# Expert results added into DRAM row sums by the scatter itself, in place of a scatter, a read back and a weighed sum

**Profile.** The page is one execution under the profiler, slowest core; times in us unless marked ns, Lnnn a source line. Parts: engine busy times, 40 slices in busy tenths (PEclk is TensorE's granted clock), DMA queues, the critical chain, the costliest instruction groups (busy, mean ns, idle before and its releaser), DMA issues. The chain is left out here.

```text
span 642.6 us, 13513 instructions
## 1 busy us (share of the span) xinstructions
PE 480.6 (75%) x4367; PEld 361.3 (56%) x4429; DVE 390.0 (61%) x1071; ACT 293.7 (46%) x720; POOL 327.7 (51%) x429
## 2 busy tenths in 40 slices
PE   1969999985788784365657313999999999999910
PEld 1836776652454452254545203888888888888710
DVE  3434688998888984577677532544555555555427
ACT  0235586746799885554432001544444443343300
POOL 3519698855888786242455760344333344344410
PEclk9989999979899998777667555999999999999975
DMA  8824442210233231110110225111111111110039
GB/s 270 124 76 159 157 153 84 92 57 12 87 100 96 68 100 35 33 34 17 42 49 34 74 99 173 43 45 48 47 51 50 52 52 51 51 52 27 26 108 309
DMA packets 51012, 52.04 MB, mean 81 GB/s; under 512 B 21792, under 2 KB 39456, under 8 KB 50816
## 3 DMA queue, kind: packets, MB, share of 16 engines
q1 hardware_dynamic: 43168, 36.93, 19.6%
q0 software_dynamic: 3408, 9.34, 4.1%
q10 hardware_dynamic: 4368, 4.90, 2.2%
HBM read 38.54 MB, written 12.62 MB: 80 GB/s over the span
## 5 line engine op out<-in xcount | busy, mean ns | idle before, releaser
L1653 ACT ACTIVATE region<-ehp,aux 128x128 f32<-128x128 f32 x312 | 88.8, 368 | 117.4 <-PE ehp L1596 113.9
L1668 POOL CAST vaug<-region 128x512 bf16<-128x512 f32 x78 | 48.1, 616 | 138.2 <-ACT region L1653 138.2
L1596 PE MATMUL ehp<-aux,w1hi 128*128 128x128 bf16 x1248 | 110.1, 220 | 0.9 <-DVE aux L1698 0.5
L1596 PE MATMUL ehp<-aux,w1lo 128*128 128x128 bf16 x624 | 107.8, 220 | 0.0
L1596 PEld LDWEIGHTS ehp<-aux,w1hi 128*128 x1248 | 98.3, 99 | 5.8 <-DVE aux L1698 0.7
L1609 PE MATMUL eyp<-w2pair,vaug 128*128 x275 | 93.3, 379 | 0.0
L1612 PE MATMUL eyp<-w2pair,vaug 128*128 x312 | 78.7, 273 | 1.9
L1712 DVE TENSOR_TENSOR aux<-eyp,wstage 128x256 f32<-128x256 f32 x39 | 16.6, 425 | 74.6 <-PE eyp L1609 74.6
L1596 PEld LDWEIGHTS ehp<-aux,w1lo 128*128 x624 | 61.5, 99 | 0.0
L1705 DVE TENSOR_TENSOR vaug<-region,vaug 128x512 bf16<-128x512 f32 x78 | 50.2, 683 | 1.8 <-POOL vaug L1668 1.8
L771 ACT ACTIVATE w2pair<-argp,w2pair 128x128 f32<-128x128 f32 x128 | 36.3, 369 | 24.8 <-PE argp L593 24.6
(11 more groups left out here) (268 smaller groups left out, 1075.2 us busy)
## 6 DMA issues: line engine op xcount, KB each, us to landing
wstage<-in_wall SPq DMA_DIRECT2D x64, 256.0 KB, 2.6
aux<-row_buf SPq DMA_DIRECT2D x39, 129.0 KB, 2.1
x_all<-in_x SPq DMA_DIRECT2D x4, 512.0 KB, 9.5
w2pair<-in_ctxT ACTq DMA_DIRECT2D x2, 1024.0 KB, 12.1
vaug<-in_ctx SPq DMA_DIRECT2D x16, 128.0 KB, 4.0
aux<-in_ctxT SPq DMA_DIRECT2D x8, 256.0 KB, 2.7
out_x<-x_all SPq DMA_DIRECT2D x8, 256.0 KB, 4.4
w2pair<-in_w1T SPq DMA_DIRECT2D x2, 512.0 KB, 4.4
```

The costliest lines, as they stand in the source:

```text
L1596: last = pe.matmul(hp[:, j % 2, f, :], w1(cc * NF + f, part), xT[:, j % 2, cc, xpart, :], start=(cc == 0 and n == 0), stop=(cc == NC - 1 a ...
L1653: last = act.activation(hf[:, j % 2, f * BLK:(f + 1) * BLK], hp[:, j % 2, f, :], ACT.Gelu, bias=b1T[:, bass.ds(e * NF + f, 1)])
L1668: pool.tensor_copy(hhi[:, j % 3, n], hf[:, j % 2, n]).then_inc(hi_done, 1)
```

**Timings so far.**

- median of 3 runs: 644.94 us (642.57 to 645.04)
- the profiled execution's own time: 644.34 us
- its span, first to last instruction: 642.6 us
- busy share: PE, DVE, ACT, POOL: 75%, 61%, 46%, 51%
- expert stage, first product to last store issued: 396 to 616 us
- last stage: 621 to 643 us

**Task.**

```
gate_probs = softmax(x_n @ Wg + bg)                  # 8 experts
p, idx = top_k(gate_probs, 2);  p = p / sum(p)        # two weights per token
h = gelu(x_n @ W1[e] + b1[e])                         # 256 -> 1024
y = h @ W2[e] + b2[e]                                 # 1024 -> 256
out = x + sum over the two chosen experts of p * y
```

**Modification.**

- y_buf (one row for each token and expert) becomes `y_sum`: one row for each token, and one block of spare rows ahead of them. SyncE presets it in the attention stage: zeros to the spare rows, and, as each batch is attended, that batch of `x_all`, with nine transfers.
- META becomes 3: each routed row carries r = exp(m2 - m1) too. VectorE forms the difference for each of six groups in `choose`, ScalarE the exponential (`ratios`), and `scatter` waits for it. The weights `wgt` at the end of the routing go.
- `destination(j)` works out the weight of each row of the block (`gate_w`), six small operations in place of two; `result` multiplies `ys` by it, a third operation on 128x256 elements.
- `store(i)` adds into `y_sum` (`compute_op=ALU.add`) and waits for the store before it to have landed. The waits of `result` and `destination` are on the same stores as before, counted on one semaphore.
- The last stage goes. SyncE and ScalarE wait for the last store in the expert stage and each copy half of `y_sum` to the output, DRAM to DRAM, 1 MB each.

```diff
-META = 2
+META = 3
-        y_buf = nc.dram_tensor("y_buf", [NBLK * BLK + 2 * T, D], F32, kind="Internal").ap()
+        y_sum = nc.dram_tensor("y_sum", [BLK + T, D], F32, kind="Internal").ap()
...
                     sp.wait_ge(made, 1)
+                    sp.dma_start(y_sum[0:BLK, :], zeros[:, 0:D]).then_inc(x_out, 16)
+                    for b in range(B):
+                        sp.wait_ge(x_done, b + 1)
+                        sp.dma_start(y_sum[BLK + b * S:BLK + (b + 1) * S, :].rearrange("(t p) d -> p t d", p=P), x_all[:, tiles_of(b)]).then_inc(x_out, 16)
...
                         pool.wait_ge(slot_ready, g + 1)
+                        pool.wait_ge(ex_ready, g + 1)
...
+                    def ratios(g):
+                        t0, n = GROUPS[g]
+                        act.wait_ge(gap_ready, g + 1)
+                        act.activation(meta[:, 2, t0:t0 + n], gap[:, t0:t0 + n], ACT.Exp).then_inc(ex_ready, 1)
...
+                        if j in chosen_in and chosen_in[j] < first_late:
+                            ratios(chosen_in[j])
+                    for g in range(first_late, len(GROUPS)):
+                        ratios(g)
                     clear_tails(act, range(1, E, 2))
...
                         dve.tensor_tensor(Cb[:, tiles], A12[:, 0, 0:n], A12[:, 1, 0:n], ALU.add).then_inc(c_ready, 1)
+                        dve.tensor_tensor(gap[:, tiles], m2[:, tiles], m1[:, tiles], ALU.subtract).then_inc(gap_ready, 1)
...
-                    dve.wait_ge(ex_ready, 1)
-                    chain(dve.tensor_scalar(g1, e2, 1.0, None, ALU.add))
-                    chain(dve.reciprocal(wgt[0], g1))
-                    chain(dve.tensor_tensor(wgt[1], e2, wgt[0], ALU.mult))
...
+            def copy_out(eng, k):
+                eng.wait_ge(y_added, 16 * NBLK)
+                eng.dma_start(out[k * HT:(k + 1) * HT, :].rearrange("(a r) d -> a (r d)", a=P),
+                              y_sum[BLK + k * HT:BLK + (k + 1) * HT, :].rearrange("(a r) d -> a (r d)", a=P)).then_inc(stored[k], 16)
+                eng.wait_ge(stored[k], 16)
...
                         pool.wait_ge(ys_ready, i + 1)
-                        pool.indirect_dma_start(y_buf[:, :], bass.IndirectOffsetOnAxis(ap=y_at[:, i % NA:i % NA + 1], axis=0),
-                                                ys[:, i % NY], None).then_inc(y_out[i % NY], 16)
+                        if i:
+                            pool.wait_ge(y_added, 16 * i)
+                        pool.indirect_dma_start(y_sum[:, :], bass.IndirectOffsetOnAxis(ap=y_at[:, i % NA:i % NA + 1], axis=0),
+                                                ys[:, i % NY], None, compute_op=ALU.add).then_inc(y_added, 16)
...
-                            dve.wait_ge(y_out[(j - NA) % NY], 16 * ((j - NA) // NY + 1))
-                        chain(dve.tensor_scalar(side[:, v:v + 1], xg_f[:, j % NX, D + 1:D + 2], nth_e[:, j:j + 1], float(T), ALU.is_equal, ALU.mult))
-                        dve.scalar_tensor_tensor(y_at[:, v:v + 1], side[:, v:v + 1], xg_f[:, j % NX, D:D + 1], spare[:, j:j + 1], ALU.add,
-                                                 ALU.max).then_inc(at_ready, 1)
+                            dve.wait_ge(y_added, 16 * (j - NA + 1))
+                        row = xg_f[:, j % NX, D:D + META]
+                        dve.tensor_tensor(y_at[:, v], row[:, 0:1], spare, ALU.max)
+                        dve.tensor_scalar(second[:, v], row[:, 1:2], nth_e[:, j:j + 1], None, ALU.is_equal)
+                        chain(dve.tensor_scalar(ratio[:, v], row[:, 2:3], 1.0, None, ALU.add))
+                        dve.tensor_scalar(gate_w[:, v], row[:, 2:3], -1.0, second[:, v], ALU.add, ALU.mult).then_inc(at_ready, 1)
+                        chain(dve.reciprocal(share[:, v], ratio[:, v]))
+                        chain(dve.tensor_scalar(gate_w[:, v], gate_w[:, v], 1.0, share[:, v], ALU.add, ALU.mult))
...
-                        dve.tensor_tensor(ys[:, i % NY], yp[:, i % 2, D:2 * D], ys[:, i % NY], ALU.add).then_inc(ys_ready, 1)
+                        chain(dve.tensor_tensor(ys[:, i % NY], yp[:, i % 2, D:2 * D], ys[:, i % NY], ALU.add))
+                        dve.tensor_scalar(ys[:, i % NY], ys[:, i % NY], w, None, ALU.mult).then_inc(ys_ready, 1)
```

More of the change, by code:

```diff
@@ L175, in program @@
         zero_in = cx.enter_context(nc.semaphore("zero_in"))
+        x_out = cx.enter_context(nc.semaphore("x_out"))
         passed_gate = cx.enter_context(nc.semaphore("passed_gate"))
@@ L1043, in program @@
         space = Space(aux, wstage[:, :], region)
-        wgt = [space.cut(P, NT) for _ in range(2)]
         block_e = space.cut(P, NBLK, dt=I32)
@@ L1047, in program @@
         nth_e = space.cut(P, NBLK)
[L1048 removed]
+        spare = space.cut(P, 1)
         b1T = space.cut(P, E * NF)
@@ L1096, in program @@
             slot = space.cut(P, 2, NT, dt=I32)
-            m1, m2, gap, e2, g1 = (space.cut(P, NT) for _ in range(5))
+            m1, m2, gap = (space.cut(P, NT) for _ in range(3))
             meta = space.cut(P, META, NT)
@@ L1110, in program @@
             ENDS = B + 3
+            first_late = len(GROUPS) - 2
             def clear_tails(eng, experts):
-                eng.wait_ge(end_ready, 2)
+                eng.wait_ge(end_ready, 1)
                 for e in experts:
@@ L1172, in scatter @@
                                 pool.indirect_dma_start(row_buf[:, :], bass.IndirectOffsetOnAxis(ap=slot[:, kx, i:i + 1], axis=0),
-                                                        packed_b[:, TB * (b % NPK) + t, :], None).then_inc(moved[b % NPK], 16)
+                                                        packed_t[:, TB * (b % NPK) + t, :], None).then_inc(moved[b % NPK], 16)
                     def squared_roots(b):
@@ L1508, in program @@
             NX, NY, NA = 4, 3, 6
-            x_in, y_out = [sem(f"x_in{u}") for u in range(NX)], [sem(f"y_out{u}") for u in range(NY)]
+            x_in, y_added = [sem(f"x_in{u}") for u in range(NX)], sem("y_added")
+            stored = [sem("stored0"), sem("stored1")]
             space = Space(aux, vaug_flat, region, wstage[:, :])
@@ L1515, in program @@
             ys = space.cut(P, NY, D, pool=0)
-            side = space.cut(P, NA, pool=0)
+            second, ratio, share, gate_w = (space.cut(P, NA, pool=0) for _ in range(4))
             y_at = space.cut(P, NA, dt=I32, pool=0)
@@ L1547, in _ @@
                     sp.wait_ge(b_in, 16)
+                    copy_out(sp, 0)
                 @block.tensor
@@ L1657, in _ @@
                         gelu(j)
+                    copy_out(act, 1)
                 @block.gpsimd
                 def _(pool):
+                    pool.wait_ge(x_out, 16 * (B + 1))
                     def high(j):
@@ L1678, in _ @@
                             store(j - 3)
-                    for v in range(NY):
-                        pool.wait_ge(y_out[v], 16 * len(range(v, NBLK, NY)))
+                    pool.wait_ge(y_added, 16 * NBLK)
                 @block.vector
@@ L1724, in _ @@
                             evacuate(j + 2)
[L1727 to L1754, removed]
-                    xo = out.rearrange("(k p) d -> p k d", p=P)
-                    for g in range(NGR):
-                        sp.dma_start(yg[g][:, 0], yv[:, 0, g * GR:(g + 1) * GR, :]).then_inc(got[g], 16)
-                    for g in range(NGR):
-                        sp.wait_ge(done, g + 1)
-                        sp.dma_start(xo[:, g * GR:(g + 1) * GR, :], x_all[:, g * GR:(g + 1) * GR, :]).then_inc(stored, 16)
-                    sp.wait_ge(stored, 16 * NGR)
 _SHAPES = {"x": (T, D), "ctx": (T, D), "ctxT": (D, T), "ifwT": (3 * D, 2 * NH), "ifb": (P, 1), "outnorm": (D,),
```

23 lines of the change are left out of this document (11 added, 12 removed).

**Effect.** Run time went down by 1.3%.

The changed kernel takes 635.9 us (median of 4 runs, 635.75 to 636.88) against 644.99 on the same chip (642.57 to 646.11): ratio 0.9867, 95% interval 0.9837 to 0.9897. A repetition on another chip, with more runs (6 against 11), gave 636.66 against 642.06, ratio 0.9915 (0.9887 to 0.9943): 5.4 us gained there, 9.1 here. The forecast was 636 in 629 to 645. The profiled execution took 636.03, with a span of 634.3 us.

A forecast was written before the change was run, and what follows sets the result against it. PE bounds the expert loop, and the change attacks the 27.9 us after the last `ys`. Four chained stores from 608.07, the copy and small terms gave a 634.4 us span, plus 1.7 is 636.1; forecast 636, range 629 to 645.

The forecast's parts named there:

- The bound: Expert loop: PE-bound, busy 197.3 of 200 us; from the last `ys` to the end 27.9 us, which the change attacks.
- The cover in the loop: Expert loop: VectorE's added work (`destination` +0.55, `result` +0.46 us) hides in its waits and `low`'s room.
- L: Chain of adding stores: time from one store's issue to the next's, 3.5 us, between 2.5 and 4.6.
- my sum: Whole kernel: 608.07 + 4 x 3.5 + 0.1 + 11.5 + 0.2 + 0.5 = 634.4 us of span.
- X: End of kernel: DRAM to DRAM copy of 2.10 MB on two queues, 11.5 us, between 8.4 and 15.1.
- The signs: Marks expected in the profile after: iterations still 5.5 us, landings 3 to 4.5, last stores 3.5 apart, copy 11 to 12.
- The attention stage: Routing and attention: six differences of 0.09 us instead of one on VectorE, +0.5 us at most, charged in full.
- The hand-over of the stages: Between expert and last stage: 3.7 us (617.4 to 621.14), listed among what goes.
- The presets for nothing: Attention stage: nine presets, 2.2 MB on SyncE's queue, cost nothing at a DMA share of 0.28 or less.
- `scatter`'s wait for nothing: Routing: `scatter`'s wait for the exponentials costs nothing, as the slots need a PE round and four more operations.
- Rival 1: Expert loop: adding stores become its bound if L exceeds about 5.5; about 681 us at L = 6.5; chance within 0.15.
- VectorE's wait after the routing: At L1476: 6.99 us, releaser remote, unexplained; were it to move, the stage could end some 6 us earlier.

The follow-up runs named there:

- the plain chain: The changed kernel with plain scatters in place of adding ones, waits for one another kept: 631.55 us, ratio 0.9843.
- copy_in_pieces: The changed kernel with xT at its old alignment, stores ahead of casts, and each queue's copy cut into four of 256 KB: 635.66 us, ratio 0.9906.
- attention_half: The kernel before with only the change's attention half (presets, META of 3, differences, exponentials, GpSimd's wait): 643.46 us against 642.01, ratio 1.0025.
- merged_before: The kernel before with its last stage moved unchanged into the expert block, without the hand-over: 636.42 us against 641.31, ratio 0.9924.
- store_twice: The changed kernel with each store preceded by a plain scatter of the same rows into a scratch buffer, waited for: 736.33 us (one run).
- two_sums: The changed kernel with two sets of row sums taken in turn, two stores in flight, output copied from the first alone: 631.29 us, ratio 0.9836.
- after_again: The changed kernel unaltered, repeated on another chip as yardstick: 636.66 us against 642.06, ratio 0.9915.

**Why the prediction was right, point by point.**

- **The bound, right.** The loop is PE's, the end is where the time went. Iterations of 5.53 and PE at 98.6% say so.
- **The cover in the loop, right.** `destination` 0.89 us where I had 1.0, the third operation 0.36 where I had 0.42, VectorE's remaining idle time 1.46 where I had 1.4. One reading in it was badly put: 3.4 us is the time from the store's issue to the next cast (591.78 to 595.18). What I had missed costs PE 1.2 us in 39 iterations and isn't work at all, but the place of `xT`; I had put the loop's change at zero.
- **L, mis-sized.** I had 3.5 from a range of 2.5 to 4.6; it is 4.45, near the upper end, 4.3 as a mean over the four links. That is 3.2 us more at the end than in my sum (17.2 against 14.0). Two parts were short: the hand-over from a landing to the next issue is 0.65, not 0.1 (the plain chain has 0.7 too), and the landing is 3.8, not the 3.4 left of my 3.5. It is still below 2.4 + 2.1, but each of those two holds a fixed part, so no run shows whether reading and writing overlap, which I had counted on.
- **X, mis-sized.** I had 11.5 between 8.4 and 15.1; from issue to the end of the span it is 8.8 (625.5 to 634.3), close to the lower bound, in which each byte counts once; to the later landing it is 8.4, the bound itself. With 1.7 of it taken as fixed, 2.1 MB move at about 296 GB/s; that is an estimate, and copy_in_pieces shows 344 to 377 in the middle. The Trainium skill (DMA: Bandwidth & Descriptors, section Latency and other measured facts) has 207 to 214 GB/s in each direction for copies between DRAM tensors at row pitches of 512 KiB and of 4 MiB padded by 4 KiB, not for a contiguous one as here. The 2.0 fixed that I took with it stands in the Trainium skill (same page, section Anatomy of one DMA) for GpSimd's path, not for these queues. Together I had made them into 12.0; here the measurement decides: even with nothing taken as fixed, 2.1 MB in 8.8 us are 238 GB/s.
- **The two errors cancel**: +3.2 and -2.9 (11.5 + 0.2 against 8.8). The median within 0.1 us of the forecast is luck to that extent; the range, built from both pairs of bounds, is what the working supported.
- **A third pair cancels too.** The sum had +0.5 for the stages ahead of the end and nothing for the loop. In the profiled execution they were -1.3 and +1.5, and the -1.3 comes with the execution, not with the change. Without it the parts are 8.5 gained at the end, less 1.5 and 1.6: 5.4 us, about what the repetition measured. The forecast's 8.2 us of gain was near the first chip's 9.1, and too high by half for the second's 5.4.
- **The signs.** Of those that I had named, the iterations, PE's share, the landings (3.8) and VectorE's idle time came as said. The stores 3.5 apart (4.45), the copy of 11 to 12 us (8.4 to landing) and the first row load within 1 us of 392.5 (391.17) did not.
- **The attention stage, mis-sized.** +0.5 in my sum, 1.6 (0.8 to 2.5) by attention_half.
- **The hand-over of the stages, right in size, wrong in rank.** I listed its 3.7 us among what goes, and merged_before shows just that between the last store and the first read (2.5 against 6.2). What I didn't ask is what the change is worth beside it: merging the stages alone took 4.9 us off (0.9924, 0.9899 to 0.995), nearly all of what the whole change gains.
- **The presets for nothing, `scatter`'s wait for nothing**: not separated from each other, and in sum not nothing.
- **Rival 1** had its mechanism right: store_twice shows what a link above the iteration costs, and more than I had for it (736 us, not 725). Its threshold was 5.5, and the link is 4.45, so it was 1.05 us away. The Trainium skill's rule that accumulating DMAs on the same bytes must wait for one another (same page, section Rules for kernel authors) was kept by every kernel here, so no run shows an update lost; what the waiting costs is 6.2 us at the end, by two_sums. From it I concluded that the chain cannot be loosened, and that goes too far. By the kernel's code a token stands at most once among the rows of one expert, so two stores for the same expert share no row but the spare ones, which are never read. Only stores for different experts have to wait for one another. A chain with waits at those places alone was not tried.
- **Open**: VectorE's wait after the routing whose releaser the profile calls remote. In the changed kernel one such wait of 3.8 us precedes L1456, and the L1476 of before has become one of 2.15 for PE. It moves from execution to execution (4.8 us in merged_before, 6.2 in attention_half, 4.9 in after_again), and so do the stages around it. No experiment was made on it.

**What to carry to other kernels.**

A scatter that adds, and waits for the one before, costs the loop next to nothing while a link (here 4.45 us: 3.8 from the start of the issue to the landing, 0.65 more to the next issue) is shorter than the loop's iteration; count it again for the last few, where the products come faster than the links, and issue those stores as early as their data allow. Before crediting a fused last stage to its arithmetic, merge the stage without it: here the boundary alone was worth half of what the end gained, and nearly all of what the kernel gained. And when a layout changes, compare the period of the bound engine's loop with its old value to the hundredth of a us: an operand that moved in SBUF can cost what no wait explains.

**What the runs showed of the hardware that I had not expected.**

- PE's iteration of 5.503 us became 5.533 when the streamed bfloat16 operand moved by 120 bytes in its partition (its offset within the pool from 5136 to 5256 bytes), with the same program and no wait, at a granted clock of 1.00. In the changed kernel, a move of 8 bytes (4872 to 4880) took 5.533 back to 5.503. All of it is in the first product.
- Two adding indirect scatters in flight to different tensors landed in 3.8 us each (median), as one alone.
- A DRAM to DRAM copy of 2.1 MB on two queues took 8.7 to 9.3 us from issue to end with pieces of 1, 2 or 8 KB.
- An adding scatter of 128 rows of 1 KB holds GpSimd 1.57 us for its issue and lands in 3.8, a plain one 0.98 and 2.4 to 2.5.
- From a landing to the issue of the store that waits for it, GpSimd took 0.65 to 0.7 us.
